# Fused attention and feed-forward block on 8 cores: the v projection moves into the attention stage, x is normalised on ScalarE, and the grid index comes as bf16 straight from PSUM

### Which function is being tuned?

```python
# x: (4, 4096, 1024) f32; 16 heads of 64; window K = 17; FFN 1024 -> 4096 -> 1024
xn = layernorm(x)
q = ln(silu(xn @ Wq));  k = ln(silu(xn @ Wkv[:, :1024]));  v = silu(xn @ Wkv[:, 1024:])   # ln per head
wp = silu(xn @ Wwin + bwin)
width, sharp = sigmoid(wp[:16]) * 8 + 0.5, sigmoid(wp[16:]) * 9.5 + 0.5
scores[w] = q . k_pad[w : w+L] / 8                     # w = 0..16, per head
attn = softmax(scores - (1 - sigmoid((width - |w-8|) * sharp)) * 10000)
a = silu(sum_w(attn[w] * v_pad[w : w+L]) @ Wout)
h = round(256 * (xn @ w1 + b1)) / 256
h = round(256 * interp(h, grid of 33 points on [-4, 4], gelu(grid))) / 256   # identity above 4, 0 below -4
f = round(256 * (h @ w2 + b2)) / 256
return x + a + f
```

### What does the change do?

Four things change together. (1) The v units leave the first block. In the second block v of tile n + 2 is projected while tile n is in attention; its silu is made from a tanh on ScalarE and a multiply on VectorE, with one PSUM buffer, and it is stored and loaded again. The scores now have one PSUM buffer, since v has the other. Because wv stays in place during the second block, only two eighths of w1 are loaded there and six at the start of the third block, where four were. (2) x is normalised by ScalarE (scale and bias) and no longer by VectorE; it is kept at 256 times its value. (3) The window projection is placed among the units and no longer behind them. (4) In the feed-forward part `hq` is gone: ScalarE reads the PSUM of w1 and writes the grid index as bf16, and VectorE's `hm` reads the same PSUM, subtracts, and so frees it.

The diff, cut to its core:

```diff
+        units = [(0, t) for t in range(4)] + [(1, t) for t in range(4)]
+        units += [(p, t) for t in range(4, 15) for p in range(2)]
+        units += [(2, 0), (0, 15), (1, 15), (1, 16)]
...
-                def x_norm(t):                      # VectorE
-                    v.tensor_scalar(xn[t % 2][0:np_, :], xr[t % 3][0:np_, :], xst[t % 2][0:np_, 12:13],
-                                    xrs[t % 2][0:np_, :], ALU.subtract, ALU.mult).then_inc(x_n, 1)
+                def x_scale(t):                     # VectorE
+                    v.scalar_tensor_tensor(xnb[t % 2][0:np_, :], xst[t % 2][0:np_, 12:13], -1.0, xrs[t % 2][0:np_, :],
+                                           ALU.mult, ALU.mult).then_inc(x_bc, 1)
+                def x_norm(t):                      # ScalarE
+                    a.activation(xn[t % 2][0:np_, :], xr[t % 3][0:np_, :], AF.Identity, bias=xnb[t % 2][0:np_, :],
+                                 scale=xrs[t % 2][0:np_, :]).then_inc(x_n, 1)
...
-                        else:                       # ScalarE, v unit in the first block
-                            a.activation(vst[t % 2]..., slot(i)..., AF.Silu).then_inc(p_silu, 1)
...
             @blk.sync                               # second block
+                for x in range(NT + 1):
+                    sync.wait_ge(v_out, x + 1)
+                    ... store v_s of tile x - 1 from vst[x % 2] (x = 0: the halo rows)
+                    if x >= 2:
+                        v_stored(x)
+                        v_load(x - 2)
             @blk.gpsimd
-                    if n in (1, 3, 5, 7):
-                        w1_load(gp, n // 2)
+                    if n in (2, 5):
+                        w1_load(gp, n // 3)
             @blk.vector
+                def v_silu(x):
+                    v.wait_ge(v_th, x + 1)
+                    ...
+                    v.scalar_tensor_tensor(vst[x % 2][0:np_, :], vth[0:np_, :], 1.0, pv[0:np_, :],
+                                           ALU.add, ALU.mult).then_inc(v_out, 1)
+                v_silu(0)
+                v_silu(1)
                 for it in range(NT + 1):
                     ...                             # lg, sme, nmx, shift, pn as before
+                    if it + 2 <= NT:
+                        v_silu(it + 2)
             @blk.scalar
+                def v_tanh(x):
+                    a.wait_ge(v_mm, x + 1)
+                    if x >= 1:
+                        a.wait_ge(v_out, x)
+                    a.activation(vth[0:np_, :], pv[0:np_, :], AF.Tanh, scale=1.0 / 512.0).then_inc(v_th, 1)
+                mask(0); v_tanh(0); v_tanh(1)
+                # per it: pt(it-2), mask(it+1), v_tanh(it+2), exp(it), oT(it-2)
             @blk.tensor
+                def v_unit(x):
+                    if x >= 1:
+                        pe.wait_ge(v_out, x)
+                    for kc in range(EC):
+                        for s in range(2):
+                            ins = pe.matmul(pv[0:m, s * 512:(s + 1) * 512], lhs,
+                                            wv[:, kc * E + s * 512:kc * E + (s + 1) * 512],
+                                            start=(kc == 0), stop=(kc == EC - 1))
+                    ins.then_inc(v_mm, 1)
+                v_unit(0); v_unit(1)
+                # per it: transposes(it-2), v_unit(it+2), scores(it+1) after c_lg(it), values(it-2)
...
             @blk.vector                             # third block
-                        v.tensor_scalar(hq[g % 3][:], ps1(g), 256.0, b1s[:, i:i + 1], ALU.mult, ALU.add
-                                        ).then_inc(f_hq, 1)
                     if 2 <= g < NG + 2:
                         slope(g - 2)
-                        vraw.step(v.scalar_tensor_tensor(hm[(g - 1) % 3][:], ix[(g - 1) % 3][:], -64.0,
-                                                         hq[(g - 1) % 3][:], ALU.mult, ALU.add))
+                    if g < NG:
+                        v.wait_ge(f_ix, g + 1)
+                        vraw.join(v)
+                        v.scalar_tensor_tensor(hm[g % 3][:], ps1(g), b1s[:, i:i + 1], ix[g % 3][:],
+                                               ALU.add, ALU.subtract).then_inc(f_hm, 1)
             @blk.scalar
-                        a.wait_ge(f_hq, g + 1)
-                        a.activation(ix[g % 3][:], hq[g % 3][:], AF.Copy, bias=-63.0 / 128.0, scale=1.0 / 64.0
+                        a.wait_ge(f_w1mm, g + 1)
+                        a.activation(ix[g % 3][:], ps1(g), AF.Identity, bias=b1i[:, g % FC:g % FC + 1], scale=1.0
                                      ).then_inc(f_ix, 1)
             @blk.gpsimd
-                for q in range(4, 8):
+                for q in range(2, 8):
                     w1_load(gp, q)
```

More of the change, by code:

```diff
@@ L168, in build_nc @@
         f_w1mm = sem("f_w1mm")
-        f_hq = sem("f_hq")
+        f_hm = sem("f_hm")
+        f_b1 = sem("f_b1")
         f_ix = sem("f_ix")
@@ L200, in build_nc @@
         nb = [at("nb%d" % i, WORK + 24576 + 2048 * i, [128, E], BF16) for i in range(4)]
-        vst = [at("vst%d" % i, WORK + 32768 + 2048 * i, [128, E], BF16) for i in range(2)]
+        wtmp = at("wtmp", WORK + 32768, [128, E], F32)
         SM = WORK + 36864
@@ L212, in build_nc @@
         xrs = [at("xrs%d" % i, SM + 1984 + 32 * i, [128, 1], F32) for i in range(2)]
-        xnhf = at("xnhf", SM + 2048, [128, EC * 16], BF16)
+        xnb = [at("xnb%d" % i, SM + 2048 + 32 * i, [128, 1], F32) for i in range(2)]
+        xnhf = at("xnhf", WORK + 44544, [128, EC * 16], BF16)
         htmp = at("htmp", SM + 2304, [128, 128], BF16)
@@ L222, in build_nc @@
         kbs = at("kbs", SM + 3392, [128, 1], F32)
[L223 to L242, removed]
+        cex = at("cex", SM + 3424, [128, 1], F32)
+        units = [(0, t) for t in range(4)] + [(1, t) for t in range(4)]
+        units += [(p, t) for t in range(4, 15) for p in range(2)]
+        units += [(2, 0), (0, 15), (1, 15), (1, 16)]
+        NU = len(units)
+        UW = units.index((2, 0))
+        lns = [i for i in range(NU) if i != UW]
+        ln_of = {i: l for l, i in enumerate(lns)}
+        ends = {lns[min(2 * b + 1, 32)]: b for b in range(17)}
         def pair_units(b):
-            e = pair_end(b)
-            return [e] if b == 16 else [e - 1, e]
+            return lns[2 * b:2 * b + 2]
         def rows_of(t):
             return 128 if t < NT else 16
[L251 to L258, removed]
+        due = {i: [] for i in range(NU + 6)}
+        for e, b in ends.items():
+            for k, u in enumerate(pair_units(b)):
+                due[e + 4 + k].append(u)
         ev_x = {t: t for t in range(4)}
@@ L263, in build_nc @@
         n_ev = 4
-        for i in range(NU + 5):
-            if i % 3 == 1 and 4 <= (i + 2) // 3 <= 16:
-                ev_x[(i + 2) // 3] = n_ev
+        for i in range(NU + 6):
+            if i % 2 == 0 and 4 <= (i + 2) // 2 <= 16:
+                ev_x[(i + 2) // 2] = n_ev
                 n_ev += 1
-            if due(i) is not None:
-                ev_n[due(i)] = n_ev
+            for u in due[i]:
+                ev_n[u] = n_ev
                 n_ev += 1
@@ L290, in x_load @@
                         sync.dma_start(out=xr[t % 3][0:16, :], in_=xh).then_inc(x_ld[t % 3], 16)
-                for t in range(7):
+                for t in range(17):
                     x_load(t)
[L294 to L302, removed]
-                        else:
[L304 to L307, removed]
             @blk.gpsimd
@@ L318, in _ @@
                              in_=Wwin.rearrange("(kc p) j -> p kc j", p=128)).then_inc(s_wwin, 16)
-                gp.memset(c25[:], 0.25)
+                gp.memset(cg0[:], -48.0)
+                gp.memset(cg1[:], -47.75)
+                gp.memset(cex[:], 1e-5 / 65536.0)
                 gp.memset(cep[:], 1e-5).then_inc(s_set, 1)
                 for b in range(17):
-                    gp.wait_ge(p_var, b + 1)
+                    gp.wait_ge(p_mean, b + 1)
                     for k, u in enumerate(pair_units(b)):
-                        np_ = rows_of(unit(u)[1])
+                        np_ = rows_of(units[u][1])
                         s = heads(sv[ln_of[u] % 4], np_)
+                        gp.wait_ge(p_sq, ln_of[u] + 1)
                         m = bmean[b % 2][0:np_, 16 * k:16 * k + 16]
@@ L355, in sums @@
                     b = l // 2
-                    np_ = rows_of(unit(i)[1])
+                    np_ = rows_of(units[i][1])
                     k = 16 * (l % 2)
-                    v.wait_ge(p_silu, i + 1)
+                    v.wait_ge(p_silu, l + 1)
                     vraw.step(v.reduce_sum(bsum[b % 2][0:np_, k:k + 16], heads(sv[l % 4], np_), AX.X))
+                    if i in ends:
+                        w = k + 16
+                        if b >= 2:
+                            v.wait_ge(p_c, 2 * b - 2)
+                        vraw.join(v)
```

(97 more changed lines are left out.)

213 lines of the change are left out of this document (116 added, 97 removed).

### What does the profiler show before the change?

The page is one execution under the profiler, slowest core; times in us unless marked ns, Lnnn a source line. Parts: engine busy times, 40 slices in busy tenths (PEclk is TensorE's granted clock), DMA queues, the critical chain, the costliest instruction groups (busy, mean ns, idle before and its releaser), DMA issues.

```text
span 954.0 us, 17914 instructions; the slowest of 8 cores (931.0 to 954.0 us)
## 1 busy us (share of the span) xinstructions
PE 784.6 (82%) x5808; PEld 380.9 (40%) x5808; DVE 743.4 (78%) x965; ACT 563.9 (59%) x817; POOL 347.7 (36%) x263
## 2 busy tenths in 40 slices
PE   0898898888715566856888899998999989999898
PEld 0344344444414455322333344443434434444343
DVE  2494788888659894729999798899997998999722
ACT  1587788888735564634666566575564665656300
POOL 1131332333286431337665533243332433333100
PEclk9998999999955555979999999999999999999999
DMA  8964244431469722984433432332423415233791
GB/s 176 193 101 111 66 112 100 96 85 45 80 106 150 136 70 56 163 160 153 126 119 121 137 118 78 111 122 78 155 67 100 132 57 166 78 118 91 204 333 71
DMA packets 80955, 113.09 MB, mean 119 GB/s; under 512 B 7744, under 2 KB 56896, under 8 KB 80608
## 3 DMA queue, kind: packets, MB, share of 16 engines
q1 hardware_dynamic: 62768, 83.48, 28.5%
q0 software_dynamic: 15072, 25.23, 18.3%
q10 hardware_dynamic: 3024, 3.24, 1.0%
HBM read 116.15 MB, written 29.39 MB: 153 GB/s over the span
## 4 chain that ended last, share of the span: by engine, by line
PE 21%; DVE 18%; DMA 10%; issue 7%; ACT 3%; DVEq 1%; POOL 0%; SPq 0%; ACTq 0%; POOLq 0%
PE PA L895 11%; DVE ghi L927 6%; PE PB L870 6%; DVE hq L967 5%; DVE hm L974 4%; DMA out<-xe 4%; PE PT L880 4%; DMA res<-xe 3%; DMA xe<-res 2%; ACT ghi L1015 2%; DVE att L981 2%; ACT att L1021 1%; DVE yq L931 1%; DVE xe L940 1%; DVE yo L959 1%
## 5 line engine op out<-in xcount | busy, mean ns | idle before, releaser
L1041 POOL TENSOR_TENSOR ghi<-ghi,glo 128x512 f32<-128x512 f32 x128 | 171.7, 1342 | 262.2 <-ACT ghi L1015 262.2
L870 PE MATMUL PB<-xnT,w1t 128*128 128x512 bf16 x1024 | 245.0, 383 | 4.9 <-DVE hq L967 3.3
L997 ACT ACTIVATE ix<-hq 128x512 int16<-128x512 int32 x128 | 80.7, 630 | 202.1 <-DVE hq L967 202.0
L927 DVE SCALAR_TENSOR_TENSOR ghi<-hm,ghi 128x512 f32<-128x512 f32 x128 | 146.5, 1145 | 18.0 <-POOL ghi L1041 18.0
L870 PEld LDWEIGHTS PB<-xnT,w1t 128*128 128x128 bf16 x1024 | 100.8, 99 | 129.8 <-issue 12.8
L895 PE MATMUL PA<-w2t,hidA 128*128 128x512 bf16 x512 | 124.9, 385 | 7.4 <-DVE yo L959 4.9
L327 POOL TENSOR_TENSOR sv<-sv,bmean 128x1024 f32<-128x1024 f32 (+1 forms) x33 | 62.0, 1895 | 180.3 <-DVE bvar L374 180.3
L967 DVE TENSOR_SCALAR hq<-PB,b1s 128x512 int32<-128x512 f32 x128 | 95.4, 745 | 24.1 <-PE PB L870 23.6
L931 DVE SCALAR_TENSOR_TENSOR yq<-glo,ghi 128x512 int32<-128x512 f32 x128 | 90.4, 706 | 13.3
L974 DVE SCALAR_TENSOR_TENSOR hm<-ix,hq 128x512 f32<-128x512 int16 x128 | 93.4, 730 | 0.0
L1015 ACT ACTIVATE ghi<-ix,c 128x512 f32<-128x512 int16 x128 | 90.4, 706 | 0.0
(11 more groups left out here) (108 smaller groups left out, 1116.5 us busy)
## 6 DMA issues: line engine op xcount, KB each, us to landing
w2t<-w2b SPq DMA_DIRECT2D x100, 256.0 KB, 2.9
xr<-xm SPq DMA_DIRECT2D x16, 512.0 KB, 8.4
w2b<-w POOLq DMA_DIRECT2D x16, 512.0 KB, 7.2
w1t<-w POOLq DMA_DIRECT2D x8, 1024.0 KB, 19.1
xe<-xm SPq DMA_DIRECT2D x32, 256.0 KB, 2.9
res<-xe SPq DMA_DIRECT2D x32, 256.0 KB, 2.5
w2big<-w2b SPq DMA_DIRECT2D x14, 512.0 KB, 11.9
vw<-v_s SPq DMA_DIRECT2D x32, 192.0 KB, 3.6
```

The costliest lines, as they stand in the source:

```text
L870: ins = pe.matmul(ps1(g), w1t[:, (i // 4) * 4096 + kc * 512 + (i % 4) * 128:(i // 4) * 4096 + kc * 512 + (i % 4 + 1) * 128], xnT[:, kc * T ...
L927: vraw.step(v.scalar_tensor_tensor(ghi[g % 3][:], hm[g % 3][:], 4.0, ghi[g % 3][:], ALU.mult, ALU.mult))
L997: a.activation(ix[g % 3][:], hq[g % 3][:], AF.Copy, bias=-63.0 / 128.0, scale=1.0 / 64.0).then_inc(f_ix, 1)
L1041: gp.tensor_tensor(ghi[g % 3][:], ghi[g % 3][:], glo[g % 3][:], ALU.subtract).then_inc(f_dg, 1)
```

### How long did it take before?

| what | value |
|---|---|
| time, median of 3 runs | 952.42 us (950.39 to 953.54) |
| profiled execution: its own time | 955.57 us |
| profiled execution: span of its slowest core | 954.0 us |
| spans of the 8 cores | 931.0 to 954.0 us |
| busy, share of the span: PE, DVE, ACT, POOL | 82%, 78%, 59%, 36% |
| chain that ended last, by engine | PE 21%, DVE 18%, DMA 10%, issue 7%, ACT 3% |

### What did the forecast say?

Bounds were ScalarE in the projections, a one-buffer loop of about 8 us per tile in attention, and PE without gaps in feed-forward. The terms -36 + 36 - 16 - 2 = -18 gave 934 us, range 908 to 966.

### What happened to the run time?

New time over old: 1.0154, so slower.

The changed kernel takes 966.89 us, median of 4 runs (964.45 to 971.18), against 952.98 us of the kernel before measured beside it (950.39 to 954.42): a ratio of 1.0154, 95% interval 1.0108 to 1.02. It is slower by 14 us, 1.5%; the profiled execution took 965.28 us, its slowest core (core 0) spans 963.7 us.

The account below looks back on a forecast made before the run.

Parts of the forecast that it names:

- The first block, forecast -36 us: Projections: without v units a tile takes 12 us instead of 12.9, bound by ScalarE; start and window projection shorten more; -36 us.
- Attention, forecast +36 us: Attention stage: an extra VectorE pass and a one-PSUM-buffer loop of about 8 us, over sixteen tiles and the start; +36 us.
- the loop of transposes, v unit, tanh and multiply: Attention: the one PSUM buffer chains these operations, with a v unit of 3.6 us, into about 8 us per tile.
- Feed-forward, rounds 1 to 3, forecast -16 us: Feed-forward rounds 1 to 3: VectorE loses `hq`, 745 ns per step, so PE runs without gaps; about -16 us.
- Round 0, forecast -14 and +12: Feed-forward round 0: losing `hq` gains some 14 us; six w1 loads instead of four take back 12.
- The way to slower: Attention: clock stays at 0.50, v unit 7.2 us, loop 11 to 12; 50 to 60 us more, about 985; slower overall 0.23.

### Why was the prediction wrong?

The forecast was 934 us, 18 us faster, in a range of 908 to 966; measured were 966.9 us, 14 us slower. The main cause of the slowdown: projecting v in the attention stage made that stage 28.4 us longer and pushed two loads of w1 into the start of the feed-forward part, where they cost about 10 us, and the first block, which gave the work up, became only 4.7 us shorter. The new feed-forward part gained 21 us (932.1 us when it alone is put into the kernel before) and could not pay for that. Against the forecast the first block alone is 31 us short.

**The first block, forecast -36 us, measured -4.7. This is the step that failed.** The forecast took TensorE, busy 22.4 of 25 us, as the pace of the old block, and the sum of ScalarE's work, 11 us per tile, as nearly the pace of the new one: 12 us per tile and not 12.9, which is 14 us over 16 tiles, and 22 us more at the start and from the window projection. Four things came out otherwise.

- TensorE's work for v was not the pace. With 54 us of v matmuls left out of the kernel before, and nothing else changed, attention began at 265.2 us and not earlier than the 263.8 before. ScalarE and VectorE are both busy 21 of 25 us there and TensorE waits for them; that a chain of round trips between them and the q and k units sets the tile is read from the timelines, no run isolates it.
- The tile did not shorten. Twelve tiles took 13.6 us each in the changed kernel and 13.4 before.
- The change brought a collision of its own. It is in the full diff and not among the four points of the change: GpSimd's subtraction starts behind the mean and no longer behind the variance. Its two passes of 1.9 us now run while VectorE does two operations of 32 columns, which take 1.10 and 1.69 us where they took 0.19. With that one wait put back the first block was 10.7 us shorter and the kernel took 954.9 us, level with the kernel before. The Trainium skill, "SBUF — State Buffer", section "Who interferes with whom", calls the port pair of VectorE and GpSimd an exclusive lock; its section "SBUF: two separate sides" adds that a VectorE operation with two SBUF inputs needs that pair against a GpSimd operation that reads SBUF, and that the loser is blocked for the whole instruction. By that rule the trace agrees: the two operations have two SBUF inputs and end with GpSimd's passes, the reduction beside them has one and is not stretched.
- The end of the block got longer. The start gained 12.9 us, as four tiles have no v unit. But from the last unit to attention pass 16.3 us and not 9.1: the chain behind the last k unit is as long as before, 16 us, and the v unit and window projection that used to run underneath have moved.

Even with the wait put back a tile takes 13.2 us and not the 12 forecast, and the block is 15.4 us shorter than before and not 36: 17 us at the start and 2.6 in twelve tiles, less 3.5 at the end. A part of what TensorE gave up went to its clock: q units took 5.3 us, partly at 1.2 GHz, and not 3.6. In that run this shows in the tile (core 0), 12.5 to 12.7 us with a fast q unit and 13.2 or more with a slow one.

**Attention, forecast +36 us, measured +28.4.** The sign and nearly the size held, the reason did not. The clock did rise, from 0.50 to 1.00 in the steady part. But the loop of transposes, v unit, tanh and multiply, said to take 8 us, does not set the tile. VectorE does: from tile to tile its usual step was 5.79 us before and is 6.92 now. With 14 of the 16 matmuls of each v unit left out it is still 6.92, at half clock, and the stage was 7.0 us shorter. With VectorE's multiply left out (v without its silu) the v units stepped by 5.90 us and the stage was 11.1 us shorter. So fifteen longer steps are 17 of the 28 us. Another 10 are the stage's start: VectorE's first pass for the maxima of the scores comes 18.1 us after the first matmul and not 8.2, behind two v units that follow each other through one PSUM buffer (13.8 with most of the v matmuls gone, 13.5 without the multiply). The rest, some 2 us, goes with single steps longer than usual, near which TensorE waits for v to be loaded back (5 us of such waits in all, none before). That the one buffer and the loads cost this was read, not tested.

**Feed-forward, rounds 1 to 3, forecast -16 us, measured -6.8, and -8.0 alone.** The mechanism is right: TensorE runs at 49 to 50 of 50 us. The term was mis-sized: 16 us is what two rows of the kernel before, TensorE at 49.2 and at 46.1 of 50, give as a mean over the 340 us; the rounds gave back half of it. Another 3.4 us came off behind the last w1 matmul, which the forecast did not have.

**Round 0, forecast -14 and +12, measured -1.4.** Both terms stand. The new steps alone made the round 12.8 us shorter. With two more loads behind attention the whole kernel took 9.8 us more; in its profiled execution, 6 us longer than its median, the round was 16.2 us longer.

**The way to slower** was said to be a clock that stays at 0.50. It did not happen; the time ended on the slower side by a path that was not named, a first block that does not follow TensorE's work.

### What carries over to other kernels?

Busy shares near 85% on three engines do not say which of them sets the pace; leave the suspected engine's work out of the stage for one run before moving it, since here 54 us of TensorE work taken away did not shorten the stage. When work is moved, price the receiving stage by its busiest engine, here VectorE at 24.2 of 25 us, and look at every load that the moved operand's buffer displaces. Look, too, at what runs underneath the last chain of a stage before moving it away. And when a GpSimd pass is released earlier, check which two-operand VectorE operations it now runs beside.

### What did the runs show of the hardware that was not expected?

- A VectorE operation of 32 columns with two SBUF inputs took 1.69 us beside a GpSimd pass and 0.19 us without it; moving one wait, and with it GpSimd's start, was worth 12 us of the kernel.
- In attention TensorE was granted 0.50 with small matmuls and busy 14.7 of 25 us, and still 0.50 with two matmuls of 512 columns more per tile (16.5 of 25). With 16 more it was granted 1.00 and did both at 21.9 of 25: the larger work cost the steady part nothing, and the stage without it was only 7.0 us shorter.
- Taking TensorE work out of the first block lowered its granted clock in some stretches (150 to 175 us, core 0: from 1.00 to 0.86), and single units went from 3.62 to 5.30 us.
